# Register counts behind matmul runs, load waits half a slot earlier, and a reordered end of a recommendation kernel

## What was changed

Four things are edited. In the loop, TensorE's registers for later waits are written behind a long run of matmuls, ahead of their use, and are used directly, with no copy. The waits for `x_in`, `w_in` and `cb_in` of slot `s + 1` are put into slot `s`, between the second half of layer 1 and the scores of tile `s - 2`. In the slots past the last tile the scores come ahead of the head, and `head1(1)` is cut: its bias and terms 0, 1, 2 and 4 come behind `head1(0)`, and term 3 (the last pooled tiles) comes after the last pooling. The two parts of each head layer have PSUM tiles of their own; ScalarE and VectorE do both parts of a layer in turn, and half of the y stores are issued by ScalarE.

```diff
-        hid1 = x1[:, :, 0:256]
-        hid2 = x2[:, 0, 0:256]
-        hid3 = x2[0:NG, 1, 0:256]
+        hid1 = [x1[:, :, 0:HCOLS[1]], x2[:, :, 0:HCOLS[2] - HCOLS[1]]]
+        hid2 = [sc[:, n, 0:HCOLS[n + 1] - HCOLS[n]] for n in range(2)]
+        hid3 = [sc[0:NG, 2 + n, 0:HCOLS[n + 1] - HCOLS[n]] for n in range(2)]
...
                 if (per_turn, known) not in counts:
-                    counts[per_turn, known] = pe.alloc_register(f"count_{per_turn}_{known}")
-                    pe.reg_mov(counts[per_turn, known], turn * per_turn + known)
-                return pe.snap(counts[per_turn, known])
+                    counts[per_turn, known] = turn * per_turn + known
+                    pe.to_reg(counts[per_turn, known])
+                return counts[per_turn, known]
...
+            def wait_for_loads(s, turn=None):
+                tokens = count(16 * (s // RX + 1), turn, 16)
+                spread = count(16 * NG * loads_of_weights(s // TW), turn, 16 * NG) if s % TW == 0 else None
+                biases = count(64 * (s // TC // RC + 1), turn, 64) if s % TC == 0 else None
+                first_wait(turn)
+                pe.wait_ge(x_in[s % RX], tokens)
+                if s >= TW and s % TW == 0:
+                    pe.wait_ge(w_in[s // TW % RW], spread)
+                if s % TC == 0:
+                    pe.wait_ge(cb_in[s // TC % RC], biases)
...
                 if s < NT:
-                    tokens = count(16 * (s // RX + 1), turn, 16)
-                    spread = count(16 * NG * loads_of_weights(s // TW), turn, 16 * NG)
-                    biases = count(64 * (s // TC // RC + 1), turn, 64)
                     evacuated = count(2 * s, turn, 12)
                     first_wait(turn)
-                    pe.wait_ge(x_in[s % RX], tokens)
                     if s < TW:
+                        wait_for_loads(s)
                         pe.wait_ge(first_w, s + 1)
-                    elif s % TW == 0:
-                        pe.wait_ge(w_in[s // TW % RW], spread)
-                    if s % TC == 0:
-                        pe.wait_ge(cb_in[s // TC % RC], biases)
...
                     layer2(t)
+                    count(2 * s + 1, turn, 12), count(s - 2, turn, 6), count(s - 1, turn, 6)
...
                     layer1_wide(s, 1)
-                if s == NT:
-                    ...
-                    head1(0)
+                    if TW <= s + 1 < NT:
+                        wait_for_loads(s + 1, turn)
...
                     score(t)
+                    if turn is not None and s + 1 < TW + TURN:
+                        count(2 * s, turn, 12), count(2 * s + 2, turn, 12), count(s + 1, turn, 6)
+                if s == NT:
...
+                    head1(0, [None, 0, 1, 2, 3, 4]).then_inc(hid1_done, 1)
+                    pe.wait_ge(h2_done, 2 * NT)
+                    head1(1, [None, 0, 1, 2, 4])
...
-            pe.wait_ge(h2_done, 2 * NT)
-            head2(0)
             pe.wait_ge(ttr_done, NT)
-            head1(1)
-            head3(0)
-            head2(1)
-            pe.wait_ge(ytanh, 1)
-            head3(1)
+            head1(1, [3]).then_inc(hid1_done, 1)
+            for n in range(2):
+                head2(n)
+            for n in range(2):
+                head3(n)
```

More of the change, by code:

```diff
@@ L224, in loads_of_weights, with store_rows @@
             return group // RW + (group % RW > 0)
-        hid1 = x1[:, :, 0:256]
-        hid2 = x2[:, 0, 0:256]
-        hid3 = x2[0:NG, 1, 0:256]
+        hid1 = [x1[:, :, 0:HCOLS[1]], x2[:, :, 0:HCOLS[2] - HCOLS[1]]]
+        hid2 = [sc[:, n, 0:HCOLS[n + 1] - HCOLS[n]] for n in range(2)]
+        hid3 = [sc[0:NG, 2 + n, 0:HCOLS[n + 1] - HCOLS[n]] for n in range(2)]
         block = ctx.enter_context(nc.Block())
+        def store_rows(queue, n, j):
+            lo, hi = T_HEAD[n] // 2, T_HEAD[n + 1] // 2
+            for z in range(2):
+                row = 2 * j + z
+                queue.dma_start(y_out[row:row + 1, 32 * lo:32 * hi].rearrange("o (t q u) -> (o q) t u", q=4, u=NU),
+                                yo[j:NG:2, z, lo:hi, :]).then_inc(y_stored, 16)
         @block.sync
@@ L336, in _ @@
             for n in range(2):
-                lo, hi = T_HEAD[n] // 2, T_HEAD[n + 1] // 2
                 sp.wait_ge(y_ready, n + 1)
[L339 to L343, removed]
+                store_rows(sp, n, 0)
             sp.wait_ge(y_stored, 2 * 16 * 4)
@@ L405, in _ @@
                 act.wait_ge(hid1_done, n + 1)
-                nc.scalar.activation(g1[:, :, cols], hid1[:, :, cols], ACT.Silu).then_inc(hsilu1, 1)
+                nc.scalar.activation(g1[:, :, cols], hid1[n], ACT.Silu).then_inc(hsilu1, 1)
+            for n in range(2):
+                cols = slice(HCOLS[n], HCOLS[n + 1])
                 act.wait_ge(hid2_done, n + 1)
-                nc.scalar.activation(g2[:, cols], hid2[:, cols], ACT.Silu).then_inc(hsilu2, 1)
+                nc.scalar.activation(g2[:, cols], hid2[n], ACT.Silu).then_inc(hsilu2, 1)
+            for n in range(2):
+                cols = slice(HCOLS[n], HCOLS[n + 1])
                 act.wait_ge(hid3_done, n + 1)
-                nc.scalar.activation(yt[:, cols], hid3[:, cols], ACT.Tanh, bias=mb3h[0:NG, 0:1],
+                nc.scalar.activation(yt[:, cols], hid3[n], ACT.Tanh, bias=mb3h[0:NG, 0:1],
                                      scale=0.5).then_inc(ytanh, 1)
+            for n in range(2):
+                act.wait_ge(y_ready, n + 1)
+                store_rows(act, n, 1)
         @block.vector
@@ L534, in _ @@
                     head_parameters()
[L535 to L550, removed]
+            for n in range(2):
+                cols = slice(HCOLS[n], HCOLS[n + 1])
+                dve.wait_ge(hsilu1, n + 1)
+                nc.vector.scalar_tensor_tensor(
+                    out=h1[:, :, cols], in0=hid1[n], scalar=ratio[:, A_M1:A_M1 + 1],
+                    in1=g1[:, :, cols], op0=ALU.mult, op1=ALU.add).then_inc(hgate1, 1)
+            for n in range(2):
+                cols = slice(HCOLS[n], HCOLS[n + 1])
+                dve.wait_ge(hsilu2, n + 1)
+                nc.vector.scalar_tensor_tensor(
+                    out=h2[:, cols], in0=hid2[n], scalar=ratio[:, A_M2:A_M2 + 1],
+                    in1=g2[:, cols], op0=ALU.mult, op1=ALU.add).then_inc(hgate2, 1)
+            for n in range(2):
+                cols = slice(HCOLS[n], HCOLS[n + 1])
+                dve.wait_ge(ytanh, n + 1)
+                nc.vector.tensor_scalar(
+                    yo[:, :, T_HEAD[n] // 2:T_HEAD[n + 1] // 2, :].rearrange("p z t u -> p t z u"),
+                    yt[:, cols].rearrange("p (t z u) -> p t z u", z=2, u=NU), 0.5, 0.5, ALU.mult,
+                    ALU.add).then_inc(y_ready, 1)
         @block.gpsimd
@@ L732, in score, with head1 @@
                 last.then_inc(sc_done, 1)
-            def head1(n):
-                ts, cols = slice(T_HEAD[n], T_HEAD[n + 1]), slice(HCOLS[n], HCOLS[n + 1])
+            def head1(n, terms):
                 half = slice(T_HEAD[n] // 2, T_HEAD[n + 1] // 2)
[L737 to L740, removed]
                 moving = [UT[:].rearrange("p z t u -> p t z u")[:, half]]
@@ L745, in head1 @@
                                   [:, 32 * late + T_HEAD[n]:32 * late + T_HEAD[n + 1]])
-                for x in range(5):
+                for x in terms:
                     for r in range(2):
-                        out = hid1[:, r, cols]
+                        out = hid1[n][:, r]
+                        if x is None:
+                            mm(out, mb_rows[64 * r:64 * r + 1, 0, :],
+                               big[64 * r:64 * r + 1, C_ONE:C_ONE + HCOLS[n + 1] - HCOLS[n]], start=True, stop=False,
+                               skip_group_check=True)
+                            continue
                         if x == 0:
@@ L753, in head1 @@
                         last = mm(out, M1[64 * r:64 * r + 64, x, :], moving[x][64 * r:64 * r + 64], start=False,
-                                  stop=x == 4)
-                last.then_inc(hid1_done, 1)
+                                  stop=x == terms[-1], skip_group_check=True)
+                return last
             def head2(n):
                 cols = slice(HCOLS[n], HCOLS[n + 1])
-                mm(hid2[:, cols], mb_rows[0:1, 1, :], one[:, 0:HCOLS[n + 1] - HCOLS[n]], start=True, stop=False,
+                mm(hid2[n], mb_rows[0:1, 1, :], one[:, 0:HCOLS[n + 1] - HCOLS[n]], start=True, stop=False,
                    skip_group_check=True)
@@ L762, in head2 @@
                 for r in range(2):
-                    last = mm(hid2[64 * r:64 * r + 64, cols], M2h[:], h1[:, r, cols], start=False, stop=True,
+                    last = mm(hid2[n][64 * r:64 * r + 64], M2h[:], h1[:, r, cols], start=False, stop=True,
                               skip_group_check=True)
@@ L769, in head3 @@
                 pe.wait_ge(hgate2, n + 1)
-                mm(hid3[:, cols], M3[:], h2[:, cols], **whole).then_inc(hid3_done, 1)
```

(11 more changed lines are left out.)

## What the kernel has to compute

```python
def dice(x, alpha):
    p = sigmoid(x)
    return p * x + (1.0 - p) * alpha * x

def din_attention(target, seq, length, p):
    t = broadcast_to(target[:, None, :], seq.shape)
    inp = concatenate([t, seq, t - seq, t * seq], axis=-1)
    h = dice(inp @ p['aW1'] + p['ab1'], p['aal1'])
    h = dice(h @ p['aW2'] + p['ab2'], p['aal2'])
    score = (h @ p['aW3'] + p['ab3'])[..., 0]
    score = where(arange(L)[None, :] < length[:, None], score, 0.0)
    return einsum('bl,bld->bd', score, seq)

pool1 = din_attention(target1, seq1, seq1_len, p)
pool2 = din_attention(target2, seq2, seq2_len, p)
emb = concatenate([user, pool1, target1, pool2, target2], axis=1)     # 2048 x 80
h = dice(emb @ mW1 + mb1, mal1)
h = dice(h @ mW2 + mb2, mal2)
return sigmoid(h @ mW3 + mb3)
```

## The kernel as it stood

| what | value |
|---|---|
| median of three runs | 397.69 us |
| profiled execution: time, span | 399.09 us, 397.3 us |
| TensorE busy in the span | 333.7 us (84%) |
| VectorE, ScalarE, GpSimd busy | 251.2, 173.5, 189.3 us |
| DMA share of 205 to 234 us | 77.5% for the main queue |
| 160 to 370 us, TensorE's granted clock | 1.00 |
| 370 to 384 us, TensorE's granted clock | 0.72 |
| 384 to 398 us, TensorE's granted clock | 0.50 |
| last VectorE operation | 392.30 us, 0.17 us long |
| stores of y, all eight, from first issue to last landing | 390.36 us, 5.49 us long |

### One profiled run, no edit

One profiled execution on the slowest core, in us unless ns is written; L12 is line 12 of the kernel. 1 busy time (PEld: TensorE's weight loads), 2 busy tenths in 40 slices (PEclk: granted clock), 3 DMA queues, 4 the chain that ended last, 5 costly groups with the idle time before them and its releaser, 6 DMA issues.

```text
span 397.3 us, 21360 instructions
## 1 busy us (share of the span) xinstructions
PE 333.7 (84%) x9058; PEld 206.6 (52%) x9058; DVE 251.2 (63%) x1213; ACT 173.5 (44%) x281; POOL 189.3 (48%) x210
## 2 busy tenths in 40 slices
PE   3404749797989989999999999999999999999753
PEld 2402425353655556555656656666665665666422
DVE  2791134364768767767767777777777777777350
ACT  1401314343545545545545555555555554555201
POOL 2690334443545575555555556556555543333300
PEclk9999978898999999999999999999999999999865
DMA  5114796486496796796696797797787777770000
GB/s 160 40 20 130 241 303 212 117 241 207 113 285 176 226 291 191 216 281 204 202 295 195 219 282 207 216 285 213 222 262 228 230 233 229 231 216 7 2 2 1
DMA packets 51393, 75.76 MB, mean 191 GB/s; under 512 B 36380, under 2 KB 38816, under 8 KB 51360
## 3 DMA queue, kind: packets, MB, share of 16 engines
q1 hardware_dynamic: 50096, 74.90, 63.8%
q10 hardware_dynamic: 1264, 0.48, 0.6%
HBM read 67.13 MB, written 2.24 MB: 175 GB/s over the span
## 4 chain that ended last, share of the span: by engine, by line
PE 67%; SPq 13%; DMA 8%; issue 5%; POOL 3%; DVE 2%; ACT 1%; ACTq 0%; POOLq 0%; DVEq 0%
PE x L692 13%; PE x L666 10%; PE x L713 10%; PE sc L728 9%; PE x L683 8%; SPq L251 6%; PE sc L722 4%; PE x L676 4%; PE x L659 3%; DMA cb<-bias_parts 3%; PE x L704 2%; SPq L241 2%; DMA X<-in_tokens_t 2%; PE x L753 2%; SPq L244 1%
## 5 line engine op out<-in xcount | busy, mean ns | idle before, releaser
L613 POOL TENSOR_TENSOR Hm<-H,M 128x800 f32<-128x800 f32 x64 | 110.4, 1725 | 168.1 <-issue 120.3
L383 ACT ACTIVATE G<-x 128x800 f32<-128x800 f32 x128 | 107.3, 838 | 156.2 <-PE x L666 147.4
L528 DVE CUSTOM_DVE_ANT_0 junk<-sc,X 128x200 f32<-128x200 f32 x512 | 151.6, 362 | 24.2 <-PE sc L728 24.2
L520 DVE SCALAR_TENSOR_TENSOR H<-x,ratio,G 128x400 f32<-128x400 f32 x128 | 75.3, 630 | 100.3 <-ACT G L391 100.3
L692 PE MATMUL x<-X,W 64*32 64x200 f32 x2048 | 79.6, 353 | 9.9 <-issue 5.2
L692 PEld LDWEIGHTS x<-X,W 64*32 64x32 f32 x2048 | 44.9, 143 | 53.4 <-issue 49.9
L391 ACT ACTIVATE G<-x 128x400 f32<-128x400 f32 x128 | 57.5, 501 | 30.5 <-PE x L713 30.5
L713 PE MATMUL x<-G,BD 64*32 64x400 f32 x1024 | 62.4, 505 | 2.3 <-issue 2.3
L666 PE MATMUL x<-X,W 64*32 64x200 f32 x2048 | 61.4, 342 | 3.0 <-issue 3.0
L683 PE MATMUL x<-X,W 64*64 64x200 f32 x1024 | 56.2, 336 | 0.5 <-issue 0.5
L728 PE MATMUL sc<-Hm,W3s 32*64 32x400 f32 x1024 | 56.3, 505 | 0.0
(11 more groups left out here) (93 smaller groups left out, 149.5 us busy)
## 6 DMA issues: line engine op xcount, KB each, us to landing
X<-in_tokens_t SPq DMA_DIRECT2D x64, 800.0 KB, 5.5
M<-mask_rows SPq DMA_DIRECT2D x32, 400.0 KB, 4.5
W<-Wc SPq DMA_DIRECT2D x160, 36.0 KB
mask_rows<-Mc SPq DMA_DIRECT2D x2, 700.0 KB
cb<-bias_parts SPq DMA_DIRECT2D x42, 9.0 KB
cb<-bias_parts SPq DMA_DIRECT2D x42, 4.5 KB
bias_parts<-C3a SPq DMA_DIRECT2D x2, 192.0 KB, 2.5
big<-in_cbig ACTq DMA_DIRECT2D x1, 333.5 KB, 3.0
```

The source lines that it names most:

```text
L383: nc.scalar.activation(G1[:, s % 2, a].rearrange("p (n m) -> p n m", n=2), x1[:, :, 0:W2C], ACT.Silu).then_inc(silu1_done, 1)
L520: nc.vector.scalar_tensor_tensor(out=H2[:, t % 2, half], in0=x2[:, b, 0:W2C], scalar=ratio[:, A_2:A_2 + 1], in1=G2[:, t % 2, half], op0=AL ...
L528: last = nc.vector.tensor_tensor_reduce(out=junk[:, u], in0=sc[:, 2 * c + a, b * L:b * L + L], in1=X[:, t % RX, u * L:u * L + L], scale=1. ...
L613: nc.gpsimd.tensor_tensor(Hm[:, t % 2], H2[:, t % 2], M2[:, t // TM % RM, t % TM], ALU.mult).then_inc(hm_done, 1)
```

## Measured

New time over old: 1.055, so slower.

The changed kernel takes 418.68 us (median of four runs, 417.94 to 419.66) against 396.9 us before: a ratio of 1.055 (95% interval 1.048 to 1.061). The forecast was 405 us, 383 to 413.

The account below looks back on a forecast made before the run. The prediction took TensorE to bound the kernel in the long middle. From the kernel before, +16 us in the loop and -7 us at the end gave about 407 us, lowered to 405 us, range 383 to 413.

Parts of the forecast that it names:

- the sign: Whole kernel: slower than before; chances slower by over 1% 0.5, within 1% 0.2, faster by over 1% 0.3.
- The main cause: Ahead of the scores at each group's start: TensorE stands about 1.2 us, as loads land some 4 us after issue.
- the other side: Group starts: biases land within 2.8 us of issue, early wait costs nothing, some 383 us; faster by over 1%: chance 0.3.
- some 7: First slot of each group: TensorE's idle 0.17 to 0.72 us ahead of layer 1, some 7 us over 20 groups.
- 0.8 us for each group: Loop's group starts: the wait ahead of the scores loses 0.8 us net of 0.4 us saved, 16 us in 20 groups.
- The counts: TensorE's register writes in the loop: with them the gain at group starts is perhaps 10 us instead of some 7.
- The end: Slots past the last tile: scores first and uninterrupted head save 6 us, stores from two queues under 1 us more.
- The last step: Whole kernel: about 407 us lowered to 405, as the landing may be a little sooner than 4 us.

## Review

### Why the prediction had the sign right and the size wrong

**The main cause, which the prediction named.** It said that the loads for a group land hardly ahead of their use, so that a wait for them ahead of the scores makes TensorE stand. That is what happened. With the waits put back to layer 1 and all else of the change kept the kernel took 386.54 us; with nothing but the early waits the kernel before took 426.08 us; with the early waits and both halves of a group's loads issued at once, mostly 0.6 to 1.4 us sooner, it took 384.29 us. The first two show that the place of the wait costs the time, the third that in the loop it does so only because the loads are late: waits in the same place cost next to nothing there once the data are in.

**The condition of the other side was put rightly.** The prediction said that the change would end near 383 us if the biases landed within the 2.8 us that lie between their issue and the early wait. In the changed kernel it was 3.1 to 4.7 us from the issue of the last biases to TensorE's restart (200.52 to 204.12, 216.38 to 221.04 and 233.73 to 236.86 us in three groups). The run with the loads issued sooner met the condition by the other end, with some 3.4 us between the issue and the early wait, and gave 384.29 us. That this is so near 383 is in part luck: its loop gained 9.3 us (254.61 against 263.88) where some 7 had been counted, and its start lost 5.1 (104.76 against 99.71) where nothing had.

**Where the size failed: 0.8 us for each group.** I had taken the lateness against the old schedule, 1.2 us, and set 0.4 us of saved idle time against it: 0.8 us in each of 20 groups, 16 us. The stretch from tile 9 to tile 63 shows 21.4 us for 18 groups, 1.19 us each on average, and the average hides two kinds of group. A mask load goes out every second tile and the weights and biases every third, so in every second group a mask load of 400 KB stands between the two halves. Mean time from the start of layer 1 of one group to that of the next (us, nine groups each):

| kernel | mask load between the halves | no mask load there |
|---|---|---|
| before | 14.79 | 14.53 |
| changed | 16.90 | 14.80 |
| early waits, loads issued sooner | 14.05 | 14.24 |

The first kind lost 2.1 us each, 19.0 of the 21.4 us, and the other 0.3 us. The prediction had read one number from each kind: the 4.3 us from the issue of the biases to TensorE's start (200.34 to 204.68 us) from a group with the mask load, the 2.8 us from the issue to the scores (214.47 to 217.31) from one without. In the first of these groups the scores of the kernel before started 1.9 us after the issue:

```profile
202.26 0.38 PE L722 MATMUL sc<-M,b3s 32*64 32x400 bf16 x8
```

So its own two numbers would have given 2.4 us of lateness there and not 1.2.

From tile 33 on, ten groups, the loss is 9.3 us (153.70 us against 144.42), 0.93 us each. The eight groups ahead of that cost 12.2 us (131.61 against 119.46), 1.5 us each. There the stalls were longer, up to 3.4 us, and behind three of them (3.39, 3.42 and 2.90 us) TensorE's clock fell. Two windows of the changed kernel, a stall and the work behind it (columns as in the windows above, the granted clock third from the end):

```profile
217.00:221.00 4.00, 1.14 (x28) 0.74 (x20) 1.18 (x2) 1.74 (x3) 2.14 (x3) 1.00 1.05 303
221.00:225.00 4.00, 3.96 (x96) 2.36 (x104) 2.38 (x16) 0.08 (x1) 0.82 (x2) 0.59 0.37 113
```

After 2.90 us of idle time the granted clock of the next 4 us was 0.59 on average, that is, mostly the 1.2 GHz level; 16 crossed matmuls took 0.93 us where they take 0.60. I had no term for this. Its size: the same TensorE program was busy 255.59 us from tile 9 to tile 63, and 251.00 us in the run with the loads issued sooner, whose clock stayed at 1.00; so 4.6 us, all of it ahead of tile 33 (116.21 against 111.61; behind it 139.38 and 139.39). In the difference from the kernel before it is hidden: at a clock of 1.00 the changed program is busy 3.9 us less than the old one (251.00 against 254.92), so that the busy time rose by only 0.7 us. Where those 3.9 us come from stays open.

The prediction knew that the delay comes back in every group, but sized it as a lateness against the old schedule. The better sum is a closed loop. SyncE starts a group's loads when TensorE has done layer 2 of the group before; the last biases go out 10.5 to 10.6 us after that group's start where a mask load stands between (from tile 33 on), and TensorE restarts 4.1 to 4.6 us after that. Then the work that is left behind the wait, 1.4 us (204.12 to 205.49), comes ahead of the next start: 16.2 us in all, as measured. Without the mask load the last biases go out after 9.2 to 10.0 us and TensorE restarts 3.2 to 3.6 us later, and the sum hardly exceeds the old 14.5 us. So where the loads pace the loop, what stands behind the wait is added to each round. With the waits moved behind the scores, that is about 1 us of matmuls put ahead of them, the rounds from tile 33 on are shorter by 1.3 us in the groups with the mask load between and by 0.4 us in the others, at a clock of 1.00 in both kernels. That the mask load makes the difference fits the run with the loads issued sooner, where it stands behind them and both kinds take about the same; as that run also issues sooner, it is not shown by itself.

**A term that was missing: the start.** Up to tile 9 the changed kernel lost 6.9 us (106.62 against 99.71), for which the prediction had nothing. The early wait also stands ahead of the scores of tile 0, ahead of the loop's entry. Timeline of TensorE at the loop's entry, changed kernel:

```profile
55.84 0.56 PE L735 MATMUL sc<-M,b3s 32*64 32x400 bf16 x8 [4.28 <-DMA X<-in_tokens_t]
...
63.38 0.93 PE L705 MATMUL x<-X,W 64*32 64x200 f32 x16 [5.65 <-issue]
```

and before:

```profile
56.84 0.93 PE L692 MATMUL x<-X,W 64*32 64x200 f32 x16 [5.17 <-issue]
...
58.20 0.54 PE L659 MATMUL x<-hot,cb 64*32 64x400 bf16 x8 [0.44 <-DMA X<-in_tokens_t]
```

Before, tile 3's tokens flew while TensorE stood at the loop's entry, where the profile names no releaser, and only 0.44 us of their flight was left. After, the 4.28 us wait comes first and the 5.65 us stall behind it. Layer 1 of tile 3 starts at 63.9 to 65.9 us in the four kernels that wait for its tokens ahead of the loop's entry (64.03 in the changed one), and at 56.7 and 58.2 us in the two that wait behind it. So this one wait costs at least 5.7 us, most of the 6.9. The rest is not settled: stalls without a releaser differ from one profile to the next in the first turn of the loop.

**The counts: some hope, little gain.** The prediction let the register writes be worth up to 3 us. With the new counts, and the waits at layer 1, the stretch from tile 9 to tile 63 took 263.92 us against 263.88. The last ten groups gained 1.2 us (143.23 against 144.42); the eight ahead lost as much (120.69 against 119.46), with a stall of 2.03 us and a fallen clock behind it.

**The end: the size right, not taken apart.** The forecast was 7 us less, from the scores put first, from a head whose first part is not interrupted by the second, and from half of the stores in another queue. From tile 63 to the end of the span it is 25.97 us against 33.71, 7.7 us less. The head's first part (from 400.21 us) now runs while VectorE pools tile 62, and the last scores start at 404.25 us with no wait, where they had waited 2.56 us. A wait for the pooling of tile 63 is left, ahead of the head's last term. The prediction did not count the clock: the same twenty head matmuls took 3.74 us before, at a granted clock of 0.55, and 2.11 us in the changed kernel, at 1.00. By the chain that ended last, first in the kernel before, then in the changed one, and the wait that is left, from the timeline:

```profile
372.51 3.74 PE x L753 x20
...
400.86 2.11 PE x L767 x20
...
407.86 0.64 PE L767 MATMUL x<-pooled,M 64*128 64x32 f32 x4 [2.56 <-DVE pooled L538]
```

The eight stores, four from each queue, land within 3.06 us of the first issue; from one queue, and with the second four ready only later, it was 5.49 us. From the end of VectorE's last operation to the last landing it is 3.0 us against 3.4 (from 413.20 and 392.47 us), so the second queue is worth about 0.4 us. All kernels with the new end have this stretch at 25.4 to 26.0 us.

**The last step.** From a sum of 407 us I went down to 405, as the landing might be sooner than 4 us, and put the top of the range at 413. It was sooner only in every second group (3.1 to 3.6 us to the restart, against 4.1 to 4.7), and the bound left no room for a lost clock or a lost start. Against the 16 us put down for the loop, the early waits took 28.3 us: 21.4 in the loop up to tile 63 and 6.9 at the start.

### What to carry to other kernels

A wait put earlier in an engine's stream takes from the engine whatever work now stands behind it. Ahead of moving one, set the landing of the data, measured from its issue, against the new place, for every kind of round and not for one: if it is not there yet, and the loads are started by the same engine's progress, the work between the two places is added to the round. Where data come late, issue them sooner; then the early wait costs nothing in the loop, and here that was worth 34 us on the same TensorE program (418.68 to 384.29 us). Whether the early wait then gains anything over the old place is not shown: no run has the sooner loads with the waits at layer 1.

A change with a good and a bad part is judged by its parts: here an end that gives back 7.7 us stood beside a wait that takes 28.3 us (6.9 at the start, 21.4 in the loop).

### What the runs showed of the hardware

- TensorE's granted clock stood at 1.00 ahead of the stalls. In the changed kernel, behind one of 2.90 us, it averaged 0.59 for 4 us; behind one of 2.49 us (restart at 189.33) the next 4 us show 1.00. With the waits back at layer 1 it averaged 0.60 over 4 us behind one of 2.03 us (restart at 111.39). So the length of the last stall alone did not decide it. The last two windows, changed kernel first (the granted clock third from the end):

```profile
189.33:193.33 4.00, 4.00 (x132) 2.70 (x136) 2.38 (x16) 1.10 (x2) 1.21 (x3) 1.00 0.38 106
...
111.39:115.39 4.00, 4.00 (x88) 2.36 (x92) 0.00 (x0) 1.31 (x3) 0.13 (x1) 0.60 0.99 287
```

- At the loop's entry TensorE stood 3.05 to 5.65 us in five of the six kernels with no releaser that the profile shows, and 10.27 us in the one whose token wait stands at the same spot. The Trainium skill, "Runtime: NRT & Kernel Launch", section "Instruction fetch mechanics", says that a taken branch out of the fetched pages must wait for a fetch. No run here shows that this is the cause: stalls without a releaser stand inside the loop's first turn as well (2.53 us at 93.63 before, 3.37 us at 99.87 in the changed kernel), and the loop's later turns show none over 0.7 us in any kernel.
- The Trainium skill, "Perfetto Trace Analysis", section "Sequencer Loop", has an instruction wait for its semaphores in the engine's queue. The trace agrees, with all of TensorE's later work behind the wait: between the last matmuls of layer 1 (217.29 and 0.85 us) and the scores at 221.04 us no other TensorE work ran.
- In the changed kernel two bias transfers of 4.5 KB each, issued behind weights and tokens, took 3.1 to 4.7 us from the issue to the restart of the engine that waited for them: 4.1 to 4.7 with a 400 KB mask load just ahead as well, 3.1 to 3.6 without.
